# Second attention and experts: the attention's preparation moved into its main block, its routing batches resized, the experts' block list made earlier, and their first loads reordered

## The chip, the core and the metric

One program runs on one core of a Trainium2 chip. Its engines work from queues of their own and meet only at semaphores: PE (TensorE, matrix products), DVE (VectorE), ACT (ScalarE), POOL (GpSimd) and SP (SyncE, which here only issues DMA transfers). The metric is the device time of one execution in microseconds (us); 3744.58 us is the median of three runs of the kernel before. Lower is better.

## What is computed

Three layers follow each other on 4 images of 384 channels and 32 x 32 points, 4096 tokens in all. The first is a full attention with relative position tables. This change leaves its code alone. What it touches are the other two, in the reference:

```python
t = _to_tokens(x)                          # 4 x 1024 tokens of 384
t = t + attn(ln(t))    # windowed: 64 memory rows + the last 64 tokens, 8 heads
u = ln(t)
probs = softmax(u @ gate_w + gate_b)       # 4 experts
masked = probs * top2_mask
masked = masked / (masked.sum(-1) + 1e-9)
h = gelu(u @ w1[e] + b1[e])                # 384 -> 1536, for the two experts e chosen
t = t + sum_e masked[e] * (h @ w2[e] + b2[e])
```

## The kernel before

Four stages run one after the other: `norm_qkv`, `attention` (the first layer), `window` (second attention, gates and routing) and `experts`. Each stage allocates its own semaphores. A stage ends at a barrier of all engines; then `clear` (L75) zeroes all of the stage's semaphores one by one on POOL, and a second barrier opens the next stage.

`window` works on 32 tiles of 128 tokens. A block of its own (from L963) prepares: DVE zeroes padded weights and inverts the softmax sums that the first attention left (`srow`, L973), SP stores the inverses (`srec`, L1025) and loads all weights on one semaphore `wl`, and POOL builds masks. A second small block (L1038) copies the 64 memory rows into all buffers. Then the main block runs a software pipeline of STEPS = 44 steps, written out by hand for each engine: in step i, tile i is projected in and normalised, tile i-4 gets its values and keys, tile i-8 its scores, tile i-10 its output projection (`residual_out`, L1392), tile i-11 its second norm (`norm_out`, L1402), tile i-12 its gate scores (`add_gate`, L1407). The first instruction of it on PE, `spread` (L1169), needs `sin`, a slice of `srec`, which SP loads per tile with `oin` and `xin` (L1076 to L1078).

Routing goes by batches of BT = 8 tiles, so four batches. After a batch's last gate score, `choose` (L1417 to L1439, DVE, with one exponential on ACT) picks two experts per token, `ranks` (PE) counts, and `place` (L1444 to L1451, DVE) computes each token's two row numbers in the list `xg`. Then POOL writes rows into `xg` with indirect DMAs (`scatter`, L1130), two per tile. They run one tile per step behind the next batch; those of the last batch come after the last step.

`experts` takes `xg` in 19 blocks of 512 rows, each of one expert. `list_tiles` (L1797 to L1825, DVE) first computes from the counts which block belongs to which expert (`tile_e`, `tile_b`, `own`). SP waits for that, then loads four steps' weights (`stage`, L1665 and L1667) and after those the first block's rows (`xr`, L1654). DVE rounds a weight block (`split_w`, L1835), POOL computes the rounding rest (L1689), PE turns the rows (L1715), ACT and DVE split them into two parts, and PE runs `first` (L1729) and `second` (L1741), 12 steps per block.

## Time and profile before

| | us |
|---|---|
| median of three runs (3743.62 to 3746.56) | 3744.58 |
| the profiled execution, own time | 3745.13 |
| its span in the trace | 3743.4 |
| stage `window`: first DMA to last clear | 1918.5 to 2704.5 |
| stage `experts`: first instruction to the end | 2704.8 to 3743.4 |

PE is busy for 3332.3 us, 89% of the span; DVE 53%, ACT 41%, POOL 40%. The page cuts the span into 40 slices of 93.6 us. PE has eight or nine tenths in nearly all of them; the exceptions are the slices in which a stage gives way to the next one: 4 tenths from 187 us, 5 tenths from 1872 us (the first attention ends, `window` opens), and 4 tenths from 2620 us (`window` ends, `experts` opens). In these tables a timeline row reads: start, duration, engine, line, operation, what it writes and reads, and in brackets how long the engine was idle before it and which instruction or transfer released it. A `q` behind an engine's name (POOLq, SPq) marks its instruction queue: semaphore work, drains and DMA issues.

### The profile page before, as it was taken

What the parts mean: (1) busy time and instruction counts of PE and PEld (TensorE: products, weight loads), DVE (VectorE), ACT (ScalarE), POOL (GpSimd) and SP (SyncE); (2) the same over time, 40 slices, a digit from 0 to 9 for tenths busy, and PEclk for the clock granted to TensorE, in tenths of its full rate; (3) what the DMA queues carried; (4) which work ended last, traced back from release to release, by engine and by line L of the source; (5) the groups of instructions that cost most, each with busy time, mean ns of one, the idle gap of its engine ahead of it and who ended that gap; (6) DMA issues with size and microseconds to landing.
All of it is one profiled execution on the core that took longest, in us unless ns stands there. A gap on an engine that the chain in (4) does not pass through costs nothing. (4 is left out here: it accounts for less than half of the span.)

```text
span 3743.4 us, 68365 instructions
## 1 busy us (share of the span) xinstructions
PE 3332.3 (89%) x25798; PEld 2463.8 (66%) x25798; DVE 1985.1 (53%) x3691; ACT 1527.4 (41%) x3147; POOL 1502.7 (40%) x1269
## 2 busy tenths in 40 slices
PE   5948989898989899999958999999489999999998
PEld 4923656565656666665634665656378888888887
DVE  5132666666676666665633434444355555555554
ACT  2114646565565555552612554445222222222221
POOL 0002525253435353442512333433445555555554
PEclk9976999999999999997978999999789999999999
DMA  4365355554637373732331001110244445444542
GB/s 164 128 161 164 105 149 139 140 143 142 151 125 174 103 178 100 179 90 64 104 65 39 26 27 44 49 35 35 80 136 125 117 127 132 124 126 110 138 127 64
DMA packets 344613, 414.84 MB, mean 111 GB/s; under 512 B 87208, under 2 KB 307560, under 8 KB 339744
## 3 DMA queue, kind: packets, MB, share of 16 engines
q1 hardware_dynamic: 329248, 382.67, 36.1%
q0 software_dynamic: 15040, 27.80, 4.1%
q8 instruction: 208, 3.41, 0.4%
q14 instruction: 117, 0.96, 0.1%
HBM read 287.09 MB, written 151.95 MB: 117 GB/s over the span
## 5 line engine op out<-in xcount | busy, mean ns | idle before, releaser
L1689 POOL TENSOR_TENSOR wr<-stage,wr 128x768 fp32r<-128x768 f32 x228 | 431.6, 1943 | 447.6 <-DVE wr L1835 447.6
L1741 PE MATMUL pd<-wr,hr 128*128 128x384 f32 x2736 | 518.0, 337 | 10.0 <-DVE yo L1856 9.9
L688 POOL TENSOR_TENSOR pr<-ug,wt 128x768 f32<-128x768 f32 (+5 forms) x192 | 200.2, 1043 | 805.0 <-DMA ug<-us 406.0
L1729 PE MATMUL pu<-xb,wr 128*128 128x512 f32 x2052 | 517.4, 396 | 1.4 <-DVE xb L1848 1.4
L1741 PEld LDWEIGHTS pd<-wr,hr 128*128 128x128 f32 x2736 | 485.2, 188 | 35.0 <-issue 16.9
L1729 PEld LDWEIGHTS pu<-xb,wr 128*128 128x128 f32 x2052 | 379.8, 188 | 72.0 <-DVE xb L1848 1.8
L1781 ACT ACTIVATE hs<-pu,b1e 128x512 f32<-128x512 f32 x228 | 157.3, 690 | 654.2 <-PE pu L1729 654.1
L837 ACT ACTIVATE pt<-ptp 128x512 f32<-128x512 f32 x512 | 274.7, 587 | 358.9 <-PE ptp L582 358.5
L726 DVE CUSTOM_DVE_ANT_0 pr<-ps_s,pr 128x1024 f32<-128x1024 f32 x256 | 313.0, 1225 | 196.2 <-PE ps_s L569 188.0
L1870 DVE CAST hr<-hs 128x512 fp32r<-128x512 f32 x228 | 177.8, 780 | 330.2 <-ACT hs L1781 329.8
L684 POOL TENSOR_TENSOR pr<-ug,wt 128x32 f32<-128x32 f32 (+5 forms) x192 | 200.2, 1043 | 372.7 <-PE rtp L597 370.6
L823 ACT ACTIVATE pr<-pr,nmax 128x1024 f32<-128x1024 f32 x256 | 295.6, 1155 | 124.8 <-DVE nmax L726 120.7
L582 PE MATMUL ptp<-ident,pr 128*128 128x128 f32 x2048 | 277.5, 279 | 33.3 <-ACT pt L837 30.4
L719 DVE STREAM_TRANSPOSE wt<-ps_s 128x480 f32<-128x480 f32 x256 | 242.6, 995 | 85.5 <-PE ps_s L550 84.0
L550 PE MATMUL ps_s<-ext,kqb 48*128 48x480 f32 x512 | 286.9, 687 | 1.0 <-DVE wt L719 0.9
L547 PE MATMUL ps_s<-ext,kqb 48*128 48x480 f32 x448 | 246.3, 679 | 40.1 <-DVE wt L719 31.1
L693 POOL TENSOR_TENSOR pr<-ug,wt 128x480 f32<-128x480 f32 (+7 forms) x256 | 280.6, 1096 | 0.0
L569 PE MATMUL ps_s<-kk,qg 48*32 48x512 f32 x4096 | 280.5, 607 | 0.0
L582 PEld LDWEIGHTS ptp<-ident,pr 128*128 128x128 f32 x2048 | 225.1, 142 | 78.5 <-issue 71.9
L612 PE MATMUL po<-pt,vh 128*49 128x128 f32 x4096 | 236.9, 274 | 39.1 <-ACT pt L837 39.1
L612 PEld LDWEIGHTS po<-pt,vh 128*49 128x49 f32 x4096 | 220.7, 124 | 54.4 <-ACT pt L837 54.2
L547 PEld LDWEIGHTS ps_s<-ext,kqb 48*128 48x128 f32 x448 | 118.8, 303 | 160.5 <-ACT kk L818 99.2
(228 smaller groups left out, 5459.5 us busy)
## 6 DMA issues: line engine op xcount, KB each, us to landing
stage<-in_w SPq DMA_DIRECT2D x456, 192.0 KB, 2.6
ug<-us SPq DMA_DIRECT2D x1024, 60.0 KB, 2.2
us<-kk SPq DMA_DIRECT2D x96, 480.0 KB, 2.6
xg<-blank SPq DMA_DIRECT2D x132, 196.0 KB, 3.0
tvx<-tve SPq DMA_DIRECT2D x120, 192.0 KB, 3.4
us<-pt SPq DMA_DIRECT2D x32, 480.0 KB, 2.6
xr<-xg SPq DMA_DIRECT2D x19, 784.0 KB, 4.5
qg<-qs SPq DMA_DIRECT2D x128, 96.0 KB, 2.8
```

The costliest lines, as they stand in the source:

```text
L547: pe.matmul(ps[:, slot, 0, 0:SPAN * WW], q.rearrange("d (n x) -> d n x", x=WW)[:, :, x], q_ext[:, :, WW - 1 - x:2 * WW - 1 - x], start=Tru ...
L550: pe.matmul(ps[:, slot, 1, 0:SPAN * WW], kqb[LO, :].rearrange("d (n x) -> d n x", x=WW)[:, :, x], ext[LO, :, WW - 1 - x:2 * WW - 1 - x], s ...
L569: mm = pe.matmul(ps[b * 32:(b + 1) * 32, n % 2, half, :], qg[rows, g % 2, b, y % GR * WW:(y % GR + 1) * WW], kk[rows].rearrange("d (b n) - ...
L582: mm = pe.matmul(ptp[:, i, k, :], rows_of(n, r0, r0 + 4), ident[:], start=True, stop=True, is_transpose=True)
L612: mm = pe.matmul(po[odd * 64:odd * 64 + HD1, pair * P:(pair + 1) * P], vh[:, b * 8 + k, :], pt[:, k, :, b * 32:(b + 1) * 32], start=(k == ...
L693: pool.tensor_tensor(rows_of(n, PADR + a, PADR + b), u[:, r:r + b - a, :], near, ALU.add).then_inc(built, 1)
L726: dve.tensor_tensor_reduce(rows, ps[:, n % 2].rearrange("p a (y x) -> p (a y) x", x=WW), rows, -1.0, BIG, ALU.add, ALU.min, nmax[:, n % 2: ...
L823: act.activation(rows, rows, ACT.Exp, bias=nmax[:, n % 2:n % 2 + 1], scale=-1.0).then_inc(exped, 1)
L837: act.activation(pt[:, i * 4:(i + 1) * 4, n % GR, :], ptp[:, i], ACT.Copy).then_inc(pt_copied, 1)
L1689: pool.tensor_tensor(wr[:, LO, j % WRING], stage[:, j % SRING], wr[:, HI, j % WRING].bitcast(F32), ALU.subtract).then_inc(w_lo, 1)
L1729: mm = pe.matmul(pu[:, j % RING, :], wr[:, a, j % WRING, c, :], xb[:, i % 2, b, c, :], start=(n == 0), stop=(n == 3 * CT - 1))
L1741: mm = pe.matmul(pd[:, t, 0:C], hr[:, a, j % RING, t * P:(t + 1) * P], wr[:, b, j % WRING, CT:2 * CT, :], start=(q == 0 and n == 0), stop= ...
```

## The change

1. `clear` deals the semaphores of all four stages out to POOL, DVE, ACT and PE in turn.
2. In `window` the two preparing blocks are gone. Their work stands in the main block with a semaphore per load: SP issues `srow`, the first weight and the bias rows, stores `srec`, waits for it, loads the first three tiles, and then the other weights; DVE inverts `srow` before it zeroes anything; the memory rows are copied in step 2 (`memory_rows` on DVE, a loop on ACT); POOL builds its masks after the first `bias_in`.
3. The batches are 8, 8, 8, 4 and 4 tiles. A batch's rows are written during the steps of the next batch, so in steps 36 to 39 two tiles per step.
4. `list_tiles` follows the last `place` in `window`; its results live outside both stages.
5. In `experts` SP loads the weights of step 0, then the first block's rows, then the weights of steps 1 to 3; DVE rounds two weight blocks, takes in the rows, then rounds the other two; ACT runs one Gelu on a single column first.

```diff
     def clear(self):
-        for s in self.sems:
-            self.nc.gpsimd.sem_clear(s)
+        nc = self.nc
+        for i, s in enumerate(self.sems):
+            (nc.gpsimd, nc.vector, nc.scalar, nc.tensor)[i % 4].sem_clear(s)
         self.nc.all_engine_barrier()
...
-    BT = N // P
-    NBAT = NTT // BT
+    IMG = N // P
+    SIZES = [8, 8, 8, 4, 4]
+    NBAT, BT = len(SIZES), max(SIZES)
+    START = [sum(SIZES[:k]) for k in range(NBAT)]
...
+        scatters = {}
+        for k in range(NBAT - 1):
+            first, n = START[k] + SIZES[k] + G_AT, SIZES[k + 1]
+            for t in range(START[k], START[k] + SIZES[k]):
+                scatters.setdefault(first + (t - START[k]) * n // SIZES[k], []).append(t)
...
+                sp.dma_start(srow[:], ssum.rearrange("h (a f) -> (h a) f", a=P // HEADS)).then_inc(rec_in, 16)
+                sp.dma_start(wp0[:], w_proj0.rearrange("(t p) n -> p t n", p=P)).then_inc(w0_in, 16)
+                for k, b in enumerate((b_proj0, qkv_b[2 * C:3 * C], proj_b)):
+                    sp.dma_start(brow[:, k], b.rearrange("(o n) -> o n", o=1).broadcast_to([P, C])).then_inc(row_in, 16)
+                sp.wait_ge(rec_set, 1)
+                sp.dma_start(srec.rearrange("h (a f) -> (h a) f", a=P // HEADS), srow[:]).then_inc(rec_out, 16)
+                sp.wait_ge(rec_out, 16)
                 for t in range(OS):
                     load_tile(t)
+                sp.dma_start(wv[:], qkv_w[:, 2 * C:3 * C].rearrange("(t p) n -> p t n", p=P)).then_inc(wv_in, 16)
...
+                sp.wait_ge(zer, 6)
...
                 sp.wait_ge(x2_out, 16 * NTT)
+                sp.wait_ge(listed, 1)
...
-                    t = i - G_AT - BT
-                    if 0 <= t < NTT:
+                    for t in scatters.get(i, ()):
                         scatter(t)
...
-                for t in range(STEPS - G_AT - BT, NTT):
+                for t in range(START[NBAT - 1], NTT):
                     scatter(t)
...
+                def memory_rows():
+                    dve.wait_ge(mem_in, 48)
+                    for i in range(1, VS):
+                        dve.tensor_copy(vp[0:MEM, i], vp[0:MEM, 0])
+                    dve.wait_ge(bq_in, 32)
+                    dve.tensor_scalar(bqk[:, 0], bqk[:, 0], SCALE, None, ALU.mult).then_inc(bq_set, 1)
+                    dve.wait_ge(row_in, 48)
+                    dve.wait_ge(gate_in, 32)
+                    dve.wait_ge(msk, 5)
+                    dve.wait_ge(made, 6)
+
+                dve.wait_ge(rec_in, 16)
+                dve.reciprocal(srow[:], srow[:]).then_inc(rec_set, 1)
...
                 scale_out(0)
...
                     if i < NTT:
                         norm_in(i)
+                    if i == 2:
+                        memory_rows()
...
-                dve.wait_ge(counted, 1)
-                dve.tensor_copy(counts[:], m0[:, 0:EXPERTS])
+                list_tiles()
...
                 weights_of = [None]
-                sp.wait_ge(listed, 2)
-                for j in range(SRING):
-                    load_weights(j)
+                load_weights(0)
                 load_tile(0)
+                for j in range(1, SRING):
+                    load_weights(j)
...
+                act.activation(hs[:, 0, 0:1], ident[:, 0:1], ACT.Gelu)
                 for c in range(CT):
                     split_x(0, c)
...
-                for j in range(AHEAD):
-                    split_w(j)
+                split_w(0)
+                split_w(1)
                 gate_tile(0)
                 for c in range(CT):
                     split_x(0, c)
+                for j in range(2, AHEAD):
+                    split_w(j)
```

SP where `window` opens, before, from the store of the inverses to the first tile's load (names: `srow` and `srec` the inverted sums, `wqk`, `wp`, `bqk`, `kb`, `vp` weights, biases and memory rows, `oin` a tile's attention output):

```order
L1025 DMA srec<-srow 128x256
L1014 DMA wqk<-in_qkv_w 128x8x48 x6
L1014 DMA wp<-in_proj_w 48x4x384
L1014 DMA bqk<-in_qkb 48x8
L1014 DMA kb<-in_mem_t 48x4x64
L1014 DMA wp<-in_proj_w 48x4x384
L1014 DMA bqk<-in_qkb 48x8
L1014 DMA kb<-in_mem_t 48x4x64
L1014 DMA vp<-in_mem 64x384
L963 UNCONDITIONAL_BRANCH
L1069 UNCONDITIONAL_BRANCH
L1076 DMA oin<-os_ 128x3x128
```

and now, from the first load on (`brow` bias rows, `xin` and `sin` the rest of a tile's loads):

```order
L1020 DMA srow<-ssum 128x256
L1021 DMA wp<-in_w_proj 128x3x384
L1023 DMA brow<-in_b_proj 128x384
L1023 DMA brow<-in_qkv_b 128x384
L1023 DMA brow<-in_proj_b 128x384
L1025 DMA srec<-srow 128x256
L1016 DMA oin<-os_ 128x3x128
L1017 DMA xin<-in_xt 128x384
L1018 DMA sin<-srec 8x128
```

The tile's loads moved up to stand right behind the store of the inverses; the weight loads that stood between come after the third tile now, and the two block ends are gone.

POOL at the end of `window`, before (`pw` probabilities, `rstd` a norm's factor, `row` token numbers, `xg` the row list):

```order
L1130 DMA xg<-row,idx 16896x392 x2
L1114 TENSOR_TENSOR pw<-pw,rinvw 128x1024
L1105 TENSOR_TENSOR rstd<-rstd,mhalf 128x1
L1122 IOTA row 128x1
L1130 DMA xg<-row,idx 16896x392 x2
L1105 TENSOR_TENSOR rstd<-rstd,mhalf 128x1
L1122 IOTA row 128x1
L1130 DMA xg<-row,idx 16896x392 x2
L1105 TENSOR_TENSOR rstd<-rstd,mhalf 128x1
L1122 IOTA row 128x1
L1130 DMA xg<-row,idx 16896x392 x20
L1068 UNCONDITIONAL_BRANCH
```

and now, from the last of four steps with doubled writes on:

```order
L1092 DMA xg<-row,idx 16896x392 x4
L1075 TENSOR_TENSOR pw<-pw,rinvw 128x1024
L1066 TENSOR_TENSOR rstd<-rstd,mhalf 128x1
L1083 IOTA row 128x1
L1092 DMA xg<-row,idx 16896x392 x2
L1066 TENSOR_TENSOR rstd<-rstd,mhalf 128x1
L1083 IOTA row 128x1
L1092 DMA xg<-row,idx 16896x392 x2
L1066 TENSOR_TENSOR rstd<-rstd,mhalf 128x1
L1083 IOTA row 128x1
L1092 DMA xg<-row,idx 16896x392 x12
L1008 UNCONDITIONAL_BRANCH
```

Of the 20 indirect DMAs in a row 16 waited for the last `place`; of the 12 now, 8 do. Behind the branch POOL had 64 semaphores to clear; now it has 19, DVE, ACT and PE 18 each.

SP where `experts` opens, before, from the last of eight weight loads to the first rows (`stage` weights, `xr` rows, `tile_e` and `tile_b` the block list, ISA small register work):

```order
L1665 DMA stage<-in_w 128x3x128
L1667 ISA
L1667 DMA stage<-in_w 128x384
L1647 TENSOR_LOAD tile_e
L1647 ISA x2
L1648 TENSOR_LOAD tile_b
L1648 ISA x2
L1654 ISA
L1654 DMA xr<-xg 128x4x392
```

and now, from the first weight load on:

```order
L1725 DMA stage<-in_w 128x3x128
L1727 DMA stage<-in_w 128x384
L1707 TENSOR_LOAD tile_e
L1707 ISA x2
L1708 TENSOR_LOAD tile_b
L1708 ISA x2
L1714 ISA
L1714 DMA xr<-xg 128x4x392
```

Before, eight weight loads stood ahead of the rows; now two do.

## Rows read from the trace of the kernel before

**Rows 1.** The page's first line.

```profile
span 3743.4 us, 68365 instructions
```

**Rows 2.** Line L78 by stage: queue, operation, count, ns min/median/max, first and last start.

```profile
L78 POOLq EVENT_SEMAPHORE_RANGE_CLEAR  x24: 44/44/48, 202.0 to 203.7; - x24
...
L78 POOLq EVENT_SEMAPHORE_RANGE_CLEAR  x37: 44/44/44, 1915.3 to 1918.2; - x37
...
L78 POOLq EVENT_SEMAPHORE_RANGE_CLEAR  x64: 44/44/44, 2699.7 to 2704.5; - x64
...
L78 POOLq EVENT_SEMAPHORE_RANGE_CLEAR  x25: 44/44/44, 3741.1 to 3743.1; - x25
```

**Rows 3.** The same view of L79: PE's semaphore instruction.

```profile
L79 PEldq EVENT_SEMAPHORE  x4: 51/51/51, 204.0 to 3743.4; - x4
```

**Rows 4.** Timeline where window opens.

```profile
1918.53 0.35 SPq L1016 DMA_DIRECT2D srow<-ssum  x1
...
1925.79 1.70 DVE L973 RECIPROCAL srow<-srow 128x256 f32<-128x256 f32 x1
...
1945.28 0.41 SPq L1076 DMA_DIRECT2D oin<-os_  x1
...
1948.85 1.65 PE L1169 MATMUL m<-sin,head_of 8*128 8x128 f32 x6 [40.55 <-DMA sin<-srec]
```

**Rows 5.** Time from issue to landing of L1016, L1025 and L1014.

```profile
DMA to landing us min/median/max: 3.1/3.1/3.1
...
DMA to landing us min/median/max: 1.8/1.8/1.8
...
DMA to landing us min/median/max: 3.2/5.1/5.9
```

**Rows 6.** Timeline: the memory rows' copies, and DVE in an early step.

```profile
1942.80 1.97 DVE L1047 COPY vp<-vp 64x384 f32<-64x384 f32 x7 [0.30 <-PEq L963]
...
1975.37 0.56 DVE L1369 TENSOR_TENSOR x<-m,xin 128x384 f32<-128x384 f32 x1 [3.58 <-PE m L1177]
```

**Rows 7.** Timeline of late steps: one row from step 35, then steps 38 to 40.

```profile
2588.58 1.86 DVE L1418 TENSOR_TENSOR g<-score,red 128x32 f32<-128x32 f32 x1
...
2629.56 1.89 POOL L1114 TENSOR_TENSOR pw<-pw,rinvw 128x1024 f32<-128x1024 f32 x1 [3.00 <-DVE rinvw L1347]
...
2640.88 0.42 DVE L1340 CUSTOM_DVE_ANT_0 pw<-psc,mask 128x256 f32<-128x256 f32 x1 [0.82 <-PE psc L1214]
...
2645.95 1.09 ACT L1521 ACTIVATE ptw<-ptr 128x512 f32<-128x512 f32 x2 [2.04 <-PE ptr L1224]
...
2648.59 0.73 PE L1270 MATMUL m<-gw,xs 128*128 128x4 f32 x6
```

**Rows 8.** Timeline of the last batch: choose, place, first and last row write.

```profile
2665.87 0.19 DVE L1417 TENSOR_REDUCE red<-score 128x8 f32<-128x32 f32 x1
...
2673.84 0.17 DVE L1451 TENSOR_SCALAR idx<-red 128x8 uint32<-128x8 f32 x1
...
2674.30 0.96 POOL L1130 DMA_INDIRECT xg<-row,idx  x1 [6.79 <-DVE idx L1451]
...
2693.26 0.96 POOL L1130 DMA_INDIRECT xg<-row,idx  x1 [0.30 <-issue]
```

**Rows 9.** Line L1068, the main block's end: POOL's drain.

```profile
L1068 POOLq DRAIN  x1: 20448/20448/20448, 2679.1 to 2679.1; - x1
```

**Rows 10.** Timeline where experts opens.

```profile
2711.19 0.42 SPq L1665 DMA_DIRECT2D stage<-in_w  x1
...
2716.76 0.39 SPq L1654 DMA_DIRECT2D xr<-xg  x1
...
2723.20 0.23 DVE L1841 COPY ids<-xr 128x4 uint32<-128x4 uint32 x1 [3.21 <-DMA xr<-xg]
...
2730.99 8.17 PE L1729 MATMUL pu<-xb,wr 128*128 128x512 f32 x27 [1.41 <-DVE xb L1848]
```

**Rows 11.** The page's DMA issues: rows of a block, count, KB, median us to landing.

```profile
xr<-xg SPq DMA_DIRECT2D x19, 784.0 KB, 4.5
```

372 lines of the change are left out of this document (185 added, 187 removed).

## Prediction

> **What bounds the kernel now.** I read first the page's PE line by slice: PE is nearly full inside every stage and has its holes where one stage gives way to the next. The change leaves the full parts alone and works on these holes, so its worth is read there, not from busy shares. Then I took the timeline at each hole. (a) At the four stage ends POOL alone clears 24, 37, 64 and 25 semaphores while all engines wait [rows 2]. (b) Where `window` opens, 30.3 us pass from the first load to PE's first product [rows 4]; PE had been idle for 40.55 us by then, waiting for `sin`. (c) At the end of `window` POOL writes rows for 19.9 us after the last `place` [rows 8], and its drain ends at 2679.1 + 20.45 = 2699.55, 5.3 us after the last write [rows 8, 9]. (d) Where `experts` opens, the barrier lets go about 0.3 us after the last clear, at 2704.8 [rows 2], and PE's first product with weights starts at 2730.99 [rows 10]: 26.2 us. All of these are serial; what is cut from them comes off the span of 3743.4 us [rows 1], as long as the steps between keep their pace.
>
> **Clears.** 24 clears took 1.7 us, 37 took 2.9, 64 took 4.8, 25 took 2.0: 11.4 in all, 0.076 apart on POOL [rows 2]. The shares are now 6, 10, 19 and 6 on POOL and 6, 9, 18 and 5 on PE. No row shows a clear on PE; its semaphore instruction takes 51 ns against 44 for the clear on POOL [rows 2, 3], so 0.088 apart by proportion; I take 0.1 for the sequencer's own pace, and PE is last: 38 x 0.1 = 3.8 us. **Gain 7.6.** Bounds: POOL's pace everywhere (41 x 0.076 = 3.1, gain 8.3), and twice POOL's pace on PE (5.7, gain 5.7). That it costs is excluded, as no engine gets more clears than POOL had.
>
> **Opening of `window`.** Now: `srow` lands 3.1 us after issue [rows 5], DVE inverts at once for 1.7 (before, it stood behind memsets until 1925.79) [rows 4], the store lands in 1.8 [rows 5], and from the first tile's load to PE's product it is 1948.85 - 1945.28 = 3.6 [rows 4]. With 0.3 for the hand-overs 10.5 us. **Gain 30.3 - 10.5 = 19.8.** The one thing that can stretch it: four loads now stand ahead of the store in SP's queue, the last of them issued some 2.3 us in, and loads of this kind took 3.2 to 5.9 us to land [rows 5], up to 8.2 against 6.7 for the store itself; had the store to wait for them, and the tile too, the gain would be 17.5. Upper end 20.3.
>
> What was moved out of the opening still has to be done. `memory_rows` puts 2.0 us of copies [rows 6] and a small scaling into step 2 on DVE, behind `norm_in`; DVE was idle for 3.58 us before each `residual_in` there, waiting for PE [rows 6], so it is hidden; uncovered it would cost 2.2. Its waits: before, everything between the end of the inversion (1927.5) and the first tile's load (1945.28) took 17.8 us, landings and two block ends included [rows 4]; counted from the third tile's load, at about 11 us, the weights have landed by 29 at the latest, and step 2 reaches `memory_rows` at about 10.5 + (1975.37 - 1948.85) = 37. On SP the fourth tile's load now queues behind the weights' issues, at some 23 us; it lands 3.6 later, and PE asks for it in step 2, at about 31. POOL's masks stand behind `bias_in` and are not read before step 8. All at nothing.
>
> **Batches.** The last batch has four tiles. From its first reduction to the end of `place` 8.1 us went into 39 DVE instructions [rows 8], 0.21 each; four running sums and four copies fewer are **a gain of 1.6**. After it POOL writes 8 times instead of 16. The writes start (2693.26 - 2674.30)/15 = 1.264 us apart [rows 8]: **a gain of 10.1**. The drain's 5.3 stays.
>
> In exchange `choose` and `place` run once more, in step 39: 31 instructions, 6.5 us, and 1.7 more, because the subtraction L1418 took 1.86 us in step 35 where it met a division on POOL [rows 7], as it will here. `choose` would hold DVE from about 2640.0 to 2646.7, and the last unit's masking, at 2640.88 before [rows 7], comes after it. Its exponentials on ACT take some 2.5 us; the copy queued behind them, at 2645.95 before, moves to 2649.3. DVE then has a residual with its statistics (1.6) and `place` (1.5), to 2652.5, and PE's gate product of the next step, at 2648.59 before [rows 7], waits for exactly that `place`. From there PE, ACT and DVE are late together: **a loss of 4.1**. Bounds: 0 (less is excluded, work is only added), and the whole 8.2.
>
> That the subtraction took 1.86 us is what the Trainium skill has a rule for (SBUF — State Buffer, Who interferes with whom): a DVE instruction with two inputs in SBUF and a GpSimd instruction that reads SBUF exclude each other for their whole length. The trace agrees, 1.86 us against 1.89 for the division [rows 7]. Without that lock the loss would be 2.4 and the sum 1.7 us lower. The same section says that copies and casts can keep GpSimd from writing descriptors, which speaks against the new place of the list, now beside the row writes; no row here shows that pair, and by that rule the writes would lose up to about 2 us and the sum be as much higher.
>
> In steps 36 to 39 POOL issues two more writes each, 2 x 1.264 = 2.5 us. POOL stood idle for 3.00 us before each step's first division there [rows 7], so nothing; uncovered, 4 x 2.5 = 10.
>
> **The list and the opening of `experts`.** `list_tiles` now runs on DVE right after the last `place`, 22 instructions to the list, some 5 us, while POOL's 9.8 us of writes and 5.3 of drain go on: hidden, and SP's wait for it is over before its wait for the writes. Then, from the barrier: the first weights were issued 6.4 us after it, about 5.2 of that the list; now at 1.1. Eight weight issues and two register reads lay between that and the rows' issue, 5.6 us [rows 10]; six issues fewer leave 2.3. The rows took 6.4 us to come [rows 10], with eight weight loads ahead; with two I take the median of all blocks, 4.5 [rows 11]. From the rows to the first product it was 7.8 us [rows 10]; 1.1 more, because DVE now rounds the second weight block ahead of the rows and that block is loaded behind them. Together 1.1 + 2.3 + 4.5 + 7.8 + 1.1 = 16.8. **Gain 26.2 - 16.8 = 9.4.** Bounds: 10.5 (no wait for the second block) and 6.4 (rows in 6.4, the block 2.2 late). The early Gelu gains nothing: PE ran 27 products in a row over the place where ACT loaded its table [rows 10].
>
> **Sum.** -7.6 - 19.8 - 1.6 - 10.1 + 4.1 - 9.4 = -44.4 us. The profiled execution took 3745.1, the median lies 0.5 below it: 3744.6 - 44.4 = **3700.2**.
>
> **Rivals.**
> 1. *POOL becomes the bound in steps 36 to 39.* The slack is 3.00 against 2.5 needed, and the second division of a step now stands behind four writes. Against it: its result is first used by PE late in the next step. Price up to 10: 3710.
> 2. *The opening gives part back*: the store and the first tiles queue behind weights, or a step waits for a late load. For it speaks that some loads took 5.9 us [rows 5]; against it the 5 to 8 us in hand worked out above. Price 5 to 12: 3705 to 3712.
> 3. *The extra batch costs nothing*, if step 40 waits for something else anyway: 3696.
> 4. *Slower than before: the weights' ring starts late and never recovers.* The loads of steps 1 to 3 go out behind the rows, and the rounding of 2 and 3 behind the splitting. If SP's ring of four then ran that much behind for good, every one of the 18 passages from block to block, where SP inserts the next rows, would stall for longer. From 2.5 us each it eats the whole gain; at 3 us it gives 3700 + 54 = 3754. Against it: a slot is refilled as soon as POOL has split it, eight steps ahead of use, and the order inside the loop is as before.
> 5. *The change doesn't do what it says*: the tile's loads start no earlier, because the store's landing was the limit all along. The store was issued at 1927.5 and landed in 1.8 [rows 4, 5], 16 us before the first tile's load; so no. Price: 3720.
>
> **How the numbers follow.** Forecast (with rival 3 inside its spread) 0.74, rival 1 0.08, rival 2 0.11, rival 4 0.03, rival 5 0.02, something not seen 0.02. All bounds on the good side together give -50.9, 3693.7; all on the bad side -32.3, 3712.3. Rivals 1 and 2 lie within, so the range is 3693 to 3713. A measurement of this kernel tells some 0.2%, 7.5 us, from no change; only rival 4 and half of the unseen fall outside: faster 0.95, same 0.02, slower 0.03.
>
> **What would show it.** Clears: the last clear on PE about 1.8 us after the drain in `window`. Opening: PE's first `spread` 10 to 13 us after the first load. Step 2: no longer than its neighbours. Steps 36 to 39: still 10.6 us; step 39 about 4 us longer, PE waiting for `place`. Tail: eight writes, then 5.3 us of drain. `experts`: first product about 17 us after the barrier; passages between blocks as before. It would be wrong if early steps stalled on loads, or if the blocks of `experts` changed their pace of some 52 us.

## The result

| kernel | median, us | runs | before beside it | ratio to before | 95% interval |
|---|---|---|---|---|---|
| the change, three jobs | 3713.09, 3713.65, 3712.80 | 4, 5, 5 | 3745.12, 3742.63, 3745.93 | 0.9915, 0.9923, 0.9912 | 0.9898 to 0.9932, 0.9909 to 0.9936, 0.9897 to 0.9927 |

The change makes the kernel faster by 29 to 33 us. The prediction said 3700.2 us, 44.4 below the median of 3744.6, and a range of 3693 to 3713; the first median, 3713.09, lies just above it. The sign was right, the size was not: a quarter to a third of the gain is missing. Both kernels also spread more than the three first runs showed: 15 executions of the kernel before took 3736.4 to 3751.1 us, four of the changed one 3708.9 to 3717.8. The first profile of the changed kernel is the lowest of these four.

### The profile page after: what moved, and what is told of

It is laid out like the page before. It is cut to its first block and busy times, and to the rows that moved or that the text cites. A ratio compares the mean times of both kernels' runs of the same rounds, so it can differ in the third digit from the quotient of the medians.

```text
span 3707.2 us, 68392 instructions
## 1 busy us (share of the span) xinstructions
PE 3339.2 (90%) x25802; PEld 2469.7 (67%) x25802; DVE 1987.8 (54%) x3714; ACT 1529.2 (41%) x3149; POOL 1504.0 (41%) x1269
## 5 line engine op out<-in xcount | busy, mean ns | idle before, releaser
L1797 PEld LDWEIGHTS pd<-wr,hr 128*128 128x128 f32 x2736 | 485.1, 188 | 35.9 <-issue 17.9
```

The source lines that it names most:

```text
L1797: mm = pe.matmul(pd[:, t, 0:C], hr[:, a, j % RING, t * P:(t + 1) * P], wr[:, b, j % WRING, CT:2 * CT, :], start=(q == 0 and n == 0), stop= ...
```

## The profile after

The page's first line; 3743.4 before [rows 1].

```profile
span 3707.2 us, 68392 instructions
```

The clears, line L79 of the changed kernel (queue, operation, count, ns min/median/max, first and last start): 41 on POOL instead of 150 [rows 2], and PE's at 56 ns, not the 51 of [rows 3].

```profile
L79 POOLq EVENT_SEMAPHORE_RANGE_CLEAR  x41: 44/44/48, 201.5 to 3706.6; - x41
...
L79 PEldq EVENT_SEMAPHORE_RANGE_CLEAR  x38: 56/56/63, 201.6 to 3706.9; - x38
```

PE's clears follow each other every 0.117 us and end each deal. From the first clear to the engines' release the four stage ends take 1.00, 1.37, 2.42 and 0.91 us against 1.91, 3.13, 5.04 and 2.28: 6.7 us less.

The timeline where `window` opens (start, us, engine and line), to be held against [rows 4]:

```profile
1916.49 0.35 SPq L1020 DMA_DIRECT2D srow<-ssum  x1
...
1918.56 1.75 DVE L1510 RECIPROCAL srow<-srow 128x256 f32<-128x256 f32 x1 [8.26 <-DMA srow<-ssum]
...
1923.18 0.38 SPq L1016 DMA_DIRECT2D oin<-os_  x1
...
1926.42 1.62 PE L1165 MATMUL m<-sin,head_of 8*128 8x128 f32 x6 [18.35 <-DMA sin<-srec]
```

PE's first `spread` stands 9.9 us behind the first load instead of 30.3. That part came as forecast, and the steps behind it kept their pace.

The end of `window`, against [rows 8, 9], and line L1008, where POOL drains:

```profile
2651.92 0.17 DVE L1425 TENSOR_REDUCE red<-score 128x4 f32<-128x16 f32 x1
...
2658.24 0.17 DVE L1462 TENSOR_SCALAR idx<-red 128x4 uint32<-128x4 f32 x1
...
2658.69 0.96 POOL L1092 DMA_INDIRECT xg<-row,idx  x1 [4.28 <-DVE idx L1462]
...
2667.56 0.96 POOL L1092 DMA_INDIRECT xg<-row,idx  x1 [0.30 <-issue]
```

```profile
L1008 POOLq DRAIN  x1: 15352/15352/15352, 2658.5 to 2658.5; - x1
```

The last batch takes 6.3 us from its first reduction to its last index (8.0 before), eight writes follow 1.27 us apart, and the drain ends 5.3 us behind the last one. The list of blocks runs on DVE beside these writes and does not slow them: 0.96 us each, as before. By the Trainium skill (SBUF — State Buffer, Who interferes with whom) copies and casts can keep GpSimd from writing descriptors, and the prediction feared up to 2 us here, an estimate without a row; the row above shows no such loss. The list's own copies and casts are small (0.15 to 0.18 us each), so nothing is shown of larger ones.

The opening of `experts`, against [rows 10]. The barrier lets go at 2676.45.

```profile
2677.55 0.41 SPq L1725 DMA_DIRECT2D stage<-in_w  x1
...
2679.84 0.39 SPq L1714 DMA_DIRECT2D xr<-xg  x1
...
2687.58 0.56 DVE L1856 CAST wr<-stage 128x768 fp32r<-128x768 f32 x1 [6.44 <-DMA stage<-in_w]
...
2688.42 0.68 DVE L1869 TENSOR_TENSOR xb<-px,xb 128x512 fp32r<-128x512 f32 x1
...
2694.34 5.06 PE L1785 MATMUL pu<-xb,wr 128*128 128x512 f32 x11 [1.41 <-DVE xb L1869]
...
2698.65 0.69 ACT L1837 ACTIVATE hs<-pu,b1e 128x512 f32<-128x512 f32 x1 [5.09 <-PE pu L1785]
```

The rows are asked for 3.4 us behind the barrier, as forecast, and landed by 2684.3. Then DVE waits until 2687.58 for the second weight block, and the first remainder of the tokens (L1869) starts 2.4 us later than it could. The first product stands 17.9 us behind the barrier (26.2 before, 16.8 forecast).

Now the losses. In step 39 the extra batch runs, and step 40 follows. The table of stretches shows step 38, 39 and 40 (the columns behind the length: PE's busy time, the granted clock, the DMA share, GB/s):

```profile
2604.30:2614.80 10.50, 9.71 (x83) 1.00 0.28 103
2614.80:2629.30 14.50, 11.34 (x97) 0.98 0.29 107
2629.30:2640.50 11.20, 10.78 (x56) 0.57 0.15 55
```

Step 39 is 3.9 us longer than its neighbours, the forecast's 4.1. But step 40 takes 11.2 us instead of 8.1: PE waited 2.8 us for ACT at the end of step 39, and its granted clock is half (1.2 instead of 2.4 GHz) for 10.2 us from 2628.66 on, before it went on.

One step has no business to be longer: step 18 takes 23.5 us instead of 20.3. DVE's and POOL's timeline there:

```profile
2213.10 0.16 DVE L1416 TENSOR_TENSOR score<-m,gb 128x4 f32<-128x4 f32 x1 [3.62 <-PE m L1277]
2213.18 0.18 DVE L1356 RECIPROCAL rinvw<-rsumw 128x4 f32<-128x4 f32 x1
2213.63 1.91 DVE L1388 TENSOR_SCALAR xn<-x,bmv,rstdw 128x384 f32<-128x384 f32 x1 [0.28 <-issue]
...
2213.43 1.89 POOL L1075 TENSOR_TENSOR pw<-pw,rinvw 128x1024 f32<-128x1024 f32 x1 [3.33 <-DVE rinvw L1356]
```

Between the reciprocal and the normalisation DVE stood idle for nothing that the profile shows (`issue`). POOL's division, which that reciprocal releases, got ahead by 0.20 us, and the normalisation took as long as the division. Where the normalisation starts first, it takes 0.48. That the one who starts first holds the other up for its whole length is what the Trainium skill says (SBUF — State Buffer, Who interferes with whom); the trace agrees, the normalisation ends 0.2 us behind the division. Only 1.5 of the 3.2 us are this; the rest is half clock, as `split_late` shows below.

And one loss lies in the first attention, whose code the change does not touch, at a passage from one pair of images to the next. PE's weight loads (PEld) and DVE's softmax steps of the changed kernel:

```profile
738.05 0.18 PEld L570 LDWEIGHTS ps_s<-kk,qg 48*32 48x32 f32 x16 [0.18 <-issue]
738.51 0.15 PEld L570 LDWEIGHTS ps_s<-kk,qg 48*32 48x32 f32 x8 [0.28 <-issue]
738.94 0.15 PEld L570 LDWEIGHTS ps_s<-kk,qg 48*32 48x32 f32 x7 [0.28 <-issue]
741.57 0.10 PEld L570 LDWEIGHTS ps_s<-kk,qg 48*32 48x32 f32 x1 [2.49 <-issue]
...
740.49 1.23 DVE L727 CUSTOM_DVE_ANT_0 pr<-ps_s,pr 128x1024 f32<-128x1024 f32 x1
...
742.63 1.23 DVE L727 CUSTOM_DVE_ANT_0 pr<-ps_s,pr 128x1024 f32<-128x1024 f32 x1 [0.90 <-PE ps_s L570]
```

The same loads, and the softmax steps, in the kernel before:

```profile
742.53 0.15 PEld L569 LDWEIGHTS ps_s<-kk,qg 48*32 48x32 f32 x8 [0.28 <-issue]
743.52 0.17 PEld L630 LDWEIGHTS po<-rt,tvx 128*48 128x48 f32 x2 [0.84 <-issue]
744.91 3.14 PEld L630 LDWEIGHTS po<-rt,tvx 128*48 128x48 f32 x51 [1.22 <-issue]
...
744.08 1.23 DVE L726 CUSTOM_DVE_ANT_0 pr<-ps_s,pr 128x1024 f32<-128x1024 f32 x1
...
745.23 1.22 DVE L726 CUSTOM_DVE_ANT_0 pr<-ps_s,pr 128x1024 f32<-128x1024 f32 x1
```

Before, PE paused behind all 32 score loads and two more; DVE had its scores, and its two softmax steps stood 1.15 us apart. Now PE pauses behind the 31st, for 2.49 us, and DVE waits for the last one: 2.13 us apart. The pause moved by three products, which are six instructions (a weight load and a product each), and six clears of the first stage are what the change adds to PE's stream ahead of the attention.

## The experiments

Theory A: the terms hold as work, and what is missing went to stretches at half clock that come and go. Theory B: the terms were mis-sized as work. Theory C came from `clears_only`: dealing out the clears moves the instruction streams of PE, DVE and ACT, and with them pauses at fixed places of these streams. Each ratio is to the kernel before in the same job.

### The changed kernel again: `after_again`

No edit.

> The changed kernel unaltered, to see what in it differs from one execution to the next: its four executions so far took 3708.9, 3712.2, 3714.0 and 3717.8 us at a mean granted clock of 0.954, 0.953, 0.952 and 0.951. Theory A (the terms of the sum hold as work, and what is missing of the gain went to stretches at half clock that come and go): the executions again spread over 5 us or more, the longer ones at the lower mean clock, about 2.5 to 3 us for each 0.001; in this profile some of the half-clock stretches of the first one (3.4 us in step 8, 3.4 us in step 18, 10.2 us in steps 39 and 40) are gone, moved or joined by others, and the steps without one are as long as before to 0.3 us. Theory B (the terms were mis-sized as work: the extra batch costs 6.9 us and not 4.1, steps 8 and 18 are 1.7 and 3.2 us longer by their order): the same steps are longer by the same amounts in this profile, and the spread is 3 us, as that of the kernel before.

Measured: 3709.5 to 3720.3 us. Step 18 is again 23.5 us with a normalisation of 1.91, step 39 14.5 and step 40 11.2, and the passage again has PE's pause behind the 31st load. Step 8, 15.0 us in the first profile, is 13.3 here. So step 8 was chance, as A said; the others come back with the kernel, as B said, though not all of them is work (`split_late`, `norm_pool`).

### Four batches of 8: `sizes8`

```diff
-    SIZES = [8, 8, 8, 4, 4]
+    SIZES = [8, 8, 8, 8]
```

> The changed kernel with four batches of 8 tiles again, all else kept. By the forecast's prices: 8 writes more in the tail +10.1, last batch +1.6, no batch in step 39 -4.1: 7.6 us slower than the changed kernel (3720.7 against its 3713.1). Theory B, by what the profile of the changed kernel shows in steps 39 and 40: +10.1 +2.4 -6.9 = 5.6 us slower (3718.7), steps 39 and 40 at 10.6 and 8.1 us. Theory A: the 6.9 us are 4.1 of work and 2.8 of a stretch at half clock that the wait brings; so steps 39 and 40 are back at 10.6 and 8.1 with no half-clock stretch in them, and the time is 5.6 to 7.6 us slower. Rival: the extra batch is worth nothing, since the writes of the tail hide elsewhere: within 2 us of the changed kernel.

Measured: 3714.31, 0.9919 (0.9905 to 0.9933). In the trace steps 39 and 40 are back at 10.6 and 8.1 us, and the first weights of `experts` go out 5.4 us later, counted from the first load of `window`: what B says. The medians differ by 0.7 us; with a spread of some 6 to 11 us in each this neither shows nor excludes the 5.

### The clears alone: `clears_only`

The kernel before with the new `clear`:

```diff
-        for s in self.sems:
-            self.nc.gpsimd.sem_clear(s)
+        nc = self.nc
+        for i, s in enumerate(self.sems):
+            (nc.gpsimd, nc.vector, nc.scalar, nc.tensor)[i % 4].sem_clear(s)
```

> The kernel before with the semaphore clears dealt over four engines and nothing else. The forecast: 7.6 us faster than before (3737.5). By the two traces, where TensorE's clears stand 0.117 us apart and end each of the four deals: 6.9 us faster (3738.2). Theory A: the clears themselves leave no trace in the clock, so the gain is 6 to 8 us and the spread of the executions stays at 3 us; rival: what the barriers give comes back at once as work that waits for data, under 3 us.

Measured: 3743.38, 0.9996 (0.9987 to 1.0006): no gain is seen, and one above 4.9 us is excluded. The clears themselves give 6.8 us in its trace. In the same trace the passage of the attention has its softmax steps 4.33 us apart (1.15 before), and tiles 20 and 26 have normalisations of 1.9 us, with steps of 21.8 instead of 20.3: 6.2 us given back. (The profile is the longest of its 11 executions, and its attention is longer than the passage explains; more on that under the range.) Neither theory had a place for that; theory C was formed here.

### Weight block 1 later: `split_late`

```diff
                 split_w(0)
-                split_w(1)
                 gate_tile(0)
...
-                for j in range(2, AHEAD):
+                for j in range(1, AHEAD):
```

> The changed kernel with VectorE's copy of weight block 1 put behind the gates and the three remainders of the tokens in the opening of the experts (block 0 stays first). In the trace VectorE waits there until 2687.58 us for that block, while the rows had landed by 2684.3 and ScalarE's first part of the tokens was done at 2686.05; the first remainder starts at 2688.42. Theory: the remainders start 2.4 us earlier, the first product stands 15.5 us behind the barrier instead of 17.9, and the whole is 2.4 us faster (3710.7). Rival: block 1 is then ready too late for the second product (it wants it 9.1 us behind the first), and nothing is gained (within 1 us).

Measured: 3708.41, 0.9911 (0.9897 to 0.9924) beside 0.9923 for the changed kernel; the two intervals overlap. The first product stands 15.9 us behind the barrier instead of 17.9, and the first Gelu 20.3 instead of 22.2. So the wait for the block costs 2 us in this opening.

This run's second attention is that of the changed kernel, and its profile splits step 18. The normalisation takes 1.91 us again, but the step 21.8 us and not 23.5. The stretches of step 18 before, in the changed kernel and here (columns as above):

```profile
2224.10:2244.40 20.30, 20.30 (x116) 1.00 0.10 31
2202.70:2226.20 23.50, 22.03 (x117) 0.93 0.08 27
2200.20:2222.00 21.80, 20.33 (x117) 1.00 0.09 30
```

At full clock throughout, the held-up normalisation costs 1.5 us. The other 1.7 come from 3.4 us at half clock, which begin in the changed kernel as PE goes on behind the wait for it. PE waits 1.47 us there in both; the half clock is in the changed kernel's three profiles, in `sizes8` and in `late_choose`, and not in this one.

### The kernel before again: `before_again`

No edit.

> The kernel before, unaltered, for a second profile beside the one the forecast was made from. Theory C (TensorE pauses while its next instructions are fetched, at a fixed place of its instruction stream; the dealt clears put 6 instructions more on TensorE ahead of the attention, which moves the pause of the passage at 744 us by 3 products, from behind the second product of L630 to ahead of the last score product of L569, for which VectorE waits): here the pause is again behind two weight loads of L630, 1.2 to 2 us long, and VectorE's two softmax steps at that passage stand 1.15 us apart, as in the first profile. Theory A alone (chance stretches at half clock): the passage differs from one execution to the next in this kernel too, with steps 1 to 3 us apart. Time 3736 to 3751 us, as in its 15 executions.

Measured: 3744.22, 0.9995 (0.9985 to 1.0005). The softmax steps stand 1.15 us apart, no normalisation but those of tiles 8 to 11 takes longer than 0.48 us, and step 18 is 20.3, as in its first profile. Step 8 is 15.0 us here and was 13.3 there.

### The first stage's clears on POOL: `norm_pool`, and once more beside the changed kernel: `norm_pool2`, `after_third`

```diff
-    def clear(self):
+    def clear(self, dealt=True):
...
-            (nc.gpsimd, nc.vector, nc.scalar, nc.tensor)[i % 4].sem_clear(s)
+            (nc.gpsimd, nc.vector, nc.scalar, nc.tensor)[i % 4 if dealt else 0].sem_clear(s)
...
-        s.clear()
+        s.clear(dealt=False)
```

> The changed kernel, with the 24 clears of the first stage on GpSimd alone again (the other stages' clears stay dealt), so that TensorE, VectorE and ScalarE start the attention with the instruction streams of the kernel before. Theory C: at the passage near 741 us TensorE's pause of 2.5 to 2.8 us ahead of the last score product goes back behind the second product of L631, VectorE's two softmax steps are again 1.15 us apart instead of 2.1 to 2.5, and the attention is 1 to 3 us shorter; the first stage's clears cost 0.9 us more; in all 0 to 2 us faster than the changed kernel (3711.7 to 3713.7). Rival (the pause hangs on the time at which the stage starts, or on chance): the steps stay 2.1 us or more apart, and the time is 0.9 us longer.

> The changed kernel with the first stage's clears on GpSimd, for the second time, beside the changed kernel. Theory C: no normalisation of 1.91 us at tile 18, softmax steps 1.15 us apart at the passage near 741 us; by the traces 3.2 or 1.5 us from step 18 and 1.0 to 3.2 us from the passage, less 0.9 us for the clears themselves: 2 to 6 us faster than the changed kernel, 34 to 37 us below before. Rival: the two differ by less than 1 us, and the pauses are made good in what follows.

> The changed kernel unaltered, timed beside the same kernel with the first stage's clears on GpSimd. Theory C: its VectorE pauses again between the division's reciprocal and the normalisation of tile 18 (normalisation 1.91 us, step 23.5 or 21.8 us instead of 20.3) and its TensorE ahead of the last score product near 741 us (softmax steps 2.1 us or more apart); it is 2 to 6 us slower than the other: 29 to 33 us below before.

Measured: 0.9893 (0.9877 to 0.9910) and 0.9894 (0.9878 to 0.9910), with 0.9912 (0.9897 to 0.9927) for the changed kernel in the second job: 3705.99 against 3712.80. In both traces the softmax steps stand 1.15 us apart, and step 18 is 20.3 us:

```profile
2218.46 0.18 DVE L1356 RECIPROCAL rinvw<-rsumw 128x4 f32<-128x4 f32 x1
2218.57 0.48 DVE L1388 TENSOR_SCALAR xn<-x,bmv,rstdw 128x384 f32<-128x384 f32 x1
...
2218.72 2.08 POOL L1075 TENSOR_TENSOR pw<-pw,rinvw 128x1024 f32<-128x1024 f32 x1 [3.33 <-DVE rinvw L1356]
```

DVE goes on at once, and it is POOL that is held up (2.08 us instead of 1.89). `after_third` has 1.91 us at tile 18 and 3.13 us at the passage. The two intervals overlap, so the 6.8 us between the medians are not exact, and they are more than the 2 to 6 us that were expected. What is exact, in both runs, is that PE's pause went back behind the second load of L631 and that DVE's is gone from tile 18. In `norm_pool` step 40 takes 7.9 us, and the granted clock is full, though step 39 is as long as before:

```profile
2616.80:2631.30 14.50, 11.35 (x97) 1.00 0.28 106
2631.30:2639.20 7.90, 6.76 (x56) 1.00 0.22 77
```

In `norm_pool2` it takes 11.3. So the 3.1 us of step 40 are clock and no work, and not every execution pays them.

### Twelve instructions more on PE: `pe12`

```diff
         for s in self.sems:
             self.nc.gpsimd.sem_clear(s)
+        for i in range(more):
+            self.nc.tensor.sem_clear(self.sems[i])
```

In the kernel before, with `more` 12 for the first stage and 0 for the others.

> The kernel before with 12 clears more on TensorE at the end of the first stage (all clears stay on GpSimd too; nothing else is changed). Theory C, a place in the stream: 6 instructions more moved TensorE's pause of the passage near 744 us from behind the second product of L630 to behind the 31st of the 32 score products; 12 more put it behind the 28th, so VectorE's two softmax steps there stand 2 us or more apart; the VectorE stream is as before, so no normalisation takes 1.9 us in the second attention; the time is 1 to 3 us longer than before. Rival (the pause moved because GpSimd has fewer instructions, or because the stage starts earlier): softmax steps 1.15 us apart, pause behind 32 score products.

Measured: 3747.87, 1.0007 (0.9996 to 1.0018). PE's weight loads at the passage:

```profile
739.34 0.18 PEld L571 LDWEIGHTS ps_s<-kk,qg 48*32 48x32 f32 x16 [0.19 <-issue]
739.79 0.14 PEld L571 LDWEIGHTS ps_s<-kk,qg 48*32 48x32 f32 x6 [0.28 <-issue]
740.22 0.14 PEld L571 LDWEIGHTS ps_s<-kk,qg 48*32 48x32 f32 x6 [0.29 <-issue]
743.18 0.14 PEld L571 LDWEIGHTS ps_s<-kk,qg 48*32 48x32 f32 x4 [2.81 <-issue]
```

16 + 6 + 6 = 28, then the pause: six products earlier than in the kernel before, as said. DVE's softmax steps stand 2.51 us apart, and no new normalisation takes 1.9. The pause hangs on the place in PE's stream, not on GpSimd's clears or on the time. The run times cannot tell a loss of 1.4 us from none.

### The window's opening and the list alone: `opening_only`

The changed kernel with the old `clear`, four batches of 8, and in `experts` (SP's loads shown; DVE's `split_w` likewise) the old order without the early Gelu:

```diff
-                load_weights(0)
+                for j in range(SRING):
+                    load_weights(j)
                 load_tile(0)
-                for j in range(1, SRING):
-                    load_weights(j)
```

> The changed kernel with three of its parts undone: clears on GpSimd alone, four batches of 8 tiles, and in the experts the four weight blocks ahead of the rows, as before (the list of blocks stays in the second attention). What is left is the opening of the second attention, -20.3 us by the two traces (-19.8 forecast), and the list out of the experts' opening, where the first weights were issued 6.4 us behind the barrier and are now issued 1.1 us behind it: -5.3. By that sum 25.6 us faster than before (3717.0 against 3742.6). Theory C: with the old streams the passage near 744 us costs nothing more than before, and step 18 of the second attention, where a pause of 0.39 us in VectorE's stream let GpSimd's division get ahead of the normalisation (1.91 us instead of 0.48), is 20.3 us long again and not 23.5, since the stream stands otherwise. Rival: the opening's gain is partly eaten in the steps behind it, and the time is above 3722.

Measured: 3720.72, 0.9934 (0.9919 to 0.9950): 24.7 us (18.7 to 30.3) faster, 25.6 by the sum. The passage is at 1.15 us and step 18 at 20.3. The large term of the forecast stands by itself; the rest of the change, 19.3 us by the forecast (24.6 for the other terms, less the list's 5.3), brought only 4 to 8 us more by the medians (0.9912 to 0.9923).

### The extra batch behind its step's work: `late_choose`

DVE's part; PE's `ranks` of this batch stands in step 40 ahead of the gates, and ACT's exponential at the end of step 39.

```diff
                         norm_out(i - L_AT)
+                    if batch_at(i - 1) == NBAT - 2:
+                        place(NBAT - 2)
...
-                    if batch_at(i) is not None:
+                    if batch_at(i) not in (None, NBAT - 2):
                         choose(batch_at(i))
...
-                    if batch_at(i) is not None:
+                    if batch_at(i) == NBAT - 2:
+                        choose(NBAT - 2)
+                    elif batch_at(i) is not None:
                         place(batch_at(i))
```

> The changed kernel with the extra batch put behind the work of its step: in step 39 VectorE chooses the batch's experts behind the second mask, the division and the residual, TensorE counts the ranks in step 40 just ahead of the gates, and VectorE places the batch there ahead of the gates' sum. If the 3.9 us of step 39 and the 3.1 us of step 40 come from the chain of the batch standing ahead of the second mask (the mask starts 6.5 us late, and TensorE, idle meanwhile, falls to half clock for 10.2 us): step 39 back at 10.6 us, no half clock in it, step 40 longer by what of the chain is left, in all 3 to 6 us faster than the changed kernel (3707.7 to 3710.7). Rival: the chain is as long wherever it stands, since step 40's gates wait for the placing: step 40 takes the 4 to 7 us and the time is within 1.5 us.

Measured: 3716.50, 0.9915 (0.9900 to 0.9929). Step 39 is back at 10.6 us, but step 40 takes 18.0: 28.6 together instead of 25.7. The rival was right about the place (the gates wait for `place`, and the chain is as long wherever it stands) and too low in size: step 40 is 9.9 us longer than before, not 4 to 7. Half clock is there too, for 10.2 us from 2638.45 on.

### Three versions on the way to a better one: `sizes10`, `warm_open`, `warm_second`

All on `norm_pool`. The first:

```diff
-    SIZES = [8, 8, 8, 4, 4]
+    SIZES = [10, 10, 8, 4]
```

> The changed kernel with the first stage's clears on GpSimd alone and the batches cut as 10, 10, 8 and 4 tiles: the last batch stays at 4 and there are as many batches as in the kernel before. In the trace the batch at tile 23 makes the steps of the second residual 18.8 and 14.3 us long where their neighbours are 17.2 and 10.6: 5.3 us that go, against some 0.8 us for the two longer batches (0.2 us for each tile more). The batch at tile 27 with its 3.9 to 6.9 us stays. Against the kernel with five batches and the same clears (35.5 us faster than before): 4 to 5 us more, 39.5 to 40.5 us faster than before. Rival: the row buffer of 12, of which a batch of 10 leaves two free, makes VectorE wait for the writes of rows: slower than with five batches.

Measured: 0.9888 (0.9871 to 0.9904) beside `norm_pool`'s 0.9893. From the first residual to the last index it takes 715.6 us; `norm_pool2`, which like it has the half clock in step 40, 720.6. The 5 us are there in the trace, but 1.0 is lost again between the last index and the stage's first clear (16.8 us against 15.7), and what is left is too little to be told by the ratio.

The other two add products of the identity; in `experts`

```diff
+                def warm(n):
+                    for _ in range(n):
+                        pe.matmul(pu[:, 0, 0:P], ident[:], ident[:], start=True, stop=True)
+
+                warm(14)
                 for c in range(CT):
                     turn_tokens(0, c)
+                    warm(3)
```

and in `window` 40 of them into `m1` ahead of the first `spread`, and

```diff
                         project_in(i)
+                    if i < QK_AT:
+                        for _ in range(6):
+                            pe.matmul(m2[:, 0:P], ident[:], ident[:], start=True, stop=True)
```

> The changed kernel with the first stage's clears on GpSimd alone and, in the opening of the experts, 14 products of the identity with itself on TensorE ahead of the first turn of the tokens and 3 behind each of the three turns; their results are overwritten. In the trace TensorE is almost idle for 8 us behind the barrier, its granted clock is half until 6 us behind the first product, and the first 27 products take 9.1 us. Theory A: an engine that is busy there is granted the full clock by the first product: the turns and the first products are shorter, the first Gelu stands 3 to 4 us less behind the barrier (18 to 19 us instead of 22), and the time is 3 to 4 us lower than without (38.5 to 39.5 us below before). Rival: the clock does not rise on such products, or they hold the turns up: within 1 us of the kernel without, or slower.

> The changed kernel with the first stage's clears on GpSimd alone and, in the opening of the second attention, 40 products of the identity with itself on TensorE ahead of the first spread and 6 in each of steps 0 to 3 between the projection and the turn. In the trace TensorE is at half clock in most of the stretch from the barrier to step 4, with 6.0 to 6.6 us of work in steps of 8.8 to 9.4 us. Theory A: at full clock steps 0 to 3 take about 6.5 us each and the head ahead of them 1.7 us less, 8 to 11 us in all (43 to 46 us below before). Rival: TensorE waits in each of these steps for VectorE, GpSimd and ScalarE, the clock falls again there, and the gain is under 4 us.

Measured: `warm_open` 0.9884 (0.9864 to 0.9903). The first Gelu stands 20.4 us behind the barrier (22.2 without): half of what was expected, because the clock rose on the products, fell again in the turns, where PE waits for ACT and DVE, and was full only from the first product on. `warm_second` 0.9874 (0.9856 to 0.9891). Steps 0, 2 and 3 take 6.3 to 6.6 us instead of about 9, but step 1 takes 10.8, because there the third tile's loads have not landed: 5 to 7 us in the trace, and the loads are the next bound (POOL waits 2.27 us there for `sin`). Neither ratio is clear of `norm_pool`'s 0.9893.

### All together: `best`, `best2`

`best` is `norm_pool` with `split_late`, `sizes10` and `warm_open`; `best2` is `norm_pool` with `split_late`, `warm_open` and `warm_second`.

> All that the runs point to, together: the first stage's clears on GpSimd alone, batches of 10, 10, 8 and 4, weight block 1's copy behind the tokens' remainders, and the products of the identity in the opening of the experts. Sum of what each is taken to give against the changed kernel with its first clears on GpSimd (35.5 us below before): 4.5 + 2.4 + 3.5 = 10.4, so 45.9 us below before. Rival: each of them shifts an instruction stream again, and a pause lands in a worse place: under 41 us below before.

> The changed kernel with the first stage's clears on GpSimd, weight block 1's copy behind the tokens' remainders, and the products of the identity in both openings; batches of 8, 8, 8, 4 and 4. By the traces against the changed kernel with those clears: the second attention's opening 6.8, the experts' opening 3.5 (the first Gelu 18.6 us behind the barrier instead of 22.2): 10.3 in all, so 45 to 48 us below before. Rival: what the openings give the later steps take back: 40 us or less.

Measured: `best` 3704.05, 0.9883 (0.9867 to 0.9900): 44 us below before, between the sum and its rival. `best2` 3694.07, 0.9866 (0.9851 to 0.9882): 50 us (44 to 56) below before, and below every execution of the changed kernel (3690.3 to 3695.6 us against 3706.4 and more). The stretches of both openings (columns as above), first in `norm_pool2`, then in `best2`:

```profile
1921.60:1940.80 19.20, 7.37 (x18) 0.50 0.71 197
...
2697.70:2703.70 6.00, 6.00 (x14) 0.50 0.24 74
```

```profile
1914.90:1931.30 16.40, 15.64 (x100) 0.84 0.75 218
...
2679.70:2683.40 3.70, 3.36 (x13) 1.00 0.27 86
```

The stretch from the barrier to the first residual is 16.4 us instead of 19.2, with the granted clock at 0.84 instead of 0.50 on the mean; the first products run at full clock, and the first Gelu stands 17.6 us behind the barrier instead of 22.4. This is the version that beats both, but not for the whole of the reason expected. Step 1 takes 13.1 us here, and from the barrier of `window` to the second residual of tile 0 it is 141.5 us, against 137.2 in `warm_second` and 142.9 to 144.3 in the five profiles with those clears and without products there: the products of that opening give 1 to 3 us in this profile and not 6.8. The openings' gain in the traces is thus 6 to 8 us; where the rest of the 12 us to `norm_pool2` comes from is open.

## Why the prediction was wrong, step by step

| term | forecast | in the traces |
|---|---|---|
| clears | -7.6 | -6.7 |
| opening of `window` | -19.8 | -20.4 |
| last batch | -1.6 | -1.6, and -0.9 at the gate ahead of it |
| eight writes fewer | -10.1 | -10.1 |
| extra batch | +4.1 | +3.9, and +3.1 of half clock in step 40 |
| opening of `experts` | -9.4 | -8.3 |
| step 18 (DVE's pause) | | +1.5, and +1.7 of half clock behind it |
| passage in the attention (PE's pause) | | +1.0 to 2.0 |
| blocks of `experts` | | +1.8 to 3.7, not clear of the spread |

The last column adds up to a gain of 32 to 35 us, against 29 to 33 by the medians.

**The step that failed is the first one**: "The change leaves the full parts alone and works on these holes". It does not leave them alone. Six clears on each of PE, DVE and ACT at the end of the first stage, and all that moved later, shift every instruction that follows, and pauses that lay where nobody waited now lie where somebody does. The forecast priced the clears only at the barriers ("That it costs is excluded, as no engine gets more clears than POOL had"); `clears_only` has 6.8 us less at the barriers and, by its interval, at most 4.9 less in all; `norm_pool` and `pe12` show through what. Steps that the change did not touch had no term; in the two where the runs show a loss it is 1.5 us of a held-up normalisation with 1.7 of half clock behind it, and 1.0 to 2.0 us at the passage.

**The extra batch** was right as work and mis-sized as time: it looked for who waits, and found PE late by 4.1 us; that half clock can come with such a wait was not counted, 3.1 us in most profiles. (By its own times the delay is 2652.5 - 2648.59 = 3.9, not 4.1; 3.9 was measured.) Putting the batch later gains nothing (`late_choose`): step 40's gates wait for `place`, as the forecast had said.

**The opening of `experts`** lost 1.1 us of its 9.4. The clause "1.1 more, because DVE now rounds the second weight block ahead of the rows" was the right place with half the price: the block came 3.3 us behind the rows, and 2.0 of that is in the first product (`split_late`), where the forecast had 1.1.

**The clears** lost 0.9, since PE's clear follows PE's clear after 0.117 us and not after the 0.1 taken. **The opening of `window`**, the writes, the drain and steps 36 to 39 (10.6 us but for the batch's) came out as said; rivals 1, 3 and 5 fell. Rival 2 in its form (late loads) fell too: `opening_only` gives the sum. Rival 4 fell: from the first product of one block to that of the next it takes 52.2 to 53.6 us, 51.9 to 52.9 before (the first block 50.2, before 49.1). From the first product to the last Gelu the changed kernel's three profiles take 990.0 to 991.0 us, the two of the kernel before 988.2 and 987.3. But other runs with the same code in `experts` take 987.2 to 991.8, and `pe12`, with the old code there, 990.2: whether the blocks lose anything stays open.

**The range** was made of the terms' bounds and had nothing for the spread of the executions. That is not the 3 us of the first three runs but 15, and in the job of 15 executions the mean granted clock is 0.946 to 0.948 in the longest and 0.949 to 0.952 in the shortest. Over the 18 profiles most of it lies in the first attention, whose code no version changes: it takes 1709.5 to 1722.9 us, with PE at half clock for 180 to 220 of them, as a rule more of it in the longer ones. A short one and the longest, `pe12` and `clears_only` (columns as above):

```profile
203.70:1913.40 1709.70, 1504.43 (x16384) 0.95 0.50 131
203.20:1926.10 1722.90, 1525.21 (x16384) 0.94 0.49 130
```

A range that allowed for half of the spread on each side would have held the result. That the first median falls 0.1 us outside and the third job's, 3712.80, inside is chance; that 11 to 15 us of the forecast gain are missing is not. The bounds were also added up wrongly: on the bad side they give -33.1 and not -32.3 (3711.5 us), on the good side -50.8. And the 2 us that the prediction put on the row writes beside the list have no row behind them; the writes took 0.96 us each, as before.

## What to carry to other kernels

An edit that only adds a few cheap instructions to an engine moves all that this engine does later against the places where its stream pauses; so compare steps that nothing touched, and if one got longer with the same work, move instructions to another engine or behind the stretch before looking for a cause in it. Of two engines that can hold each other up, see which starts first and by how much: here a lead of 0.15 us one way or 0.20 the other decided over 1.4 us of one operation and 1.5 us of a step, or 3.2 where half clock came behind it. Where a new wait stops TensorE, price the work behind it at half clock too. In an opening in which TensorE has nothing to do, products whose results nobody reads can buy some of that back: 1.8 us in one opening here, 5 to 7 in the other, but 1 to 3 in another profile of it. And before a range is given, time the kernel often enough to know its spread.

## What the runs showed of the hardware

- TensorE pauses at fixed places of its instruction stream. At the passage of the attention one transfer of the queue that the page calls `instruction` (16 KB) is under way: it starts at 738.38 us and takes 1.66 in the changed kernel, and PE goes on at 741.57; in the kernel before 741.68, 1.65 and 744.91; in `pe12` 740.09, 1.58 and 743.18. PE goes on 1.5 to 1.6 us behind its end each time. In `clears_only` the transfer starts only 1.4 us into the pause, at 745.71, and the pause lasts 4.68 us instead of 2.49: PE goes on at 748.98, again 1.6 us behind the transfer's end. That the pause is the wait for these instructions is argued from that; that it hangs on the place in the stream is shown by the shifts of 3 and 6 products for 6 and 12 instructions. The page counts 4.4 MB of instructions moved during the execution:

```profile
q8 instruction: 208, 3.41, 0.4%
q14 instruction: 117, 0.96, 0.1%
```

- VectorE's pause is shorter: 0.39 us from the start of the reciprocal to the next instruction of its queue, a semaphore wait, and 0.035 in `norm_pool`. No transfer was traced to it. It mattered because the same reciprocal released POOL's division.
- A semaphore clear costs PE 0.117 us, DVE 0.084, POOL 0.071 and ACT 0.066, start to start (medians in the changed kernel).
- The same wait of TensorE was followed by a granted clock of 0.57 in step 40 of one profile and by 1.00 in another, and the same step 18 by 0.93 in one and 1.00 in another: half clock comes in some executions and not in others, and it more than doubles what the hold-up of 1.5 us costs.
